# Another order of the first four and the last three batches of an attention block, on four engines

### Which function is being tuned?

```python
x = x + _L0_cond_ref(...)                # mixture of experts
...
xn = ln(x, g_norm)                       # x is (16, 128, 128)
q = (xn @ Wq).reshape(b, n, HEADS, DIM_HEAD).transpose(0, 2, 1, 3)   # 16 heads of 64
kv = xn @ Wkv                            # one key and value head
...
q = l2norm(q) * q_scale
k = l2norm(k) * k_scale
sim = jnp.einsum('bhid,bjd->bhij', q, k) * SCALE
...
sim = sim + attn_bias                    # relative position and null key
...
attn = jax.nn.softmax(sim, axis=-1)
out = jnp.einsum('bhij,bjd->bhid', attn, v)
out = out.transpose(0, 2, 1, 3).reshape(b, n, HEADS * DIM_HEAD)
return ln(out @ Wout, g_out)             # added to x
```

### Which lines change?

The calls in the written-out parts stand in another order on all four engines. No call is added or removed, no call's body changes, and `step(n)` for batches 4 to 14 is the same. Cut to the two ends of the lists:

```diff
@@ -610,76 +610,76 @@
             queries(0, 0)
             keys_values(0)
             biases(1)
+            biases(2)
             normalised_T(1)
-            biases(2)
-            normalised_T(2)
             biases(3)
-            normalised_T(3)
             keys_T(0)
             queries_T(0, 0)
             queries_T(0, 1)
             keys_values(1)
             scores(0, 0)
+            queries(1, 1)
             queries(1, 0)
-            queries(1, 1)
             scores(0, 1)
+            normalised_T(2)
+            queries_T(1, 0)
             probs_T(0, 0)
-            queries_T(1, 0)
-            probs_T(0, 1)
             keys_T(1)
             queries_T(1, 1)
...
                 step(n)
             queries(B - 1, 0)
+            values(B - 3, 0)
+            keys_values(B - 1)
+            probs_T(B - 3, 3)
             queries(B - 1, 1)
-            values(B - 3, 0)
-            probs_T(B - 3, 3)
+            values(B - 3, 1)
             scores(B - 2, 1)
-            keys_values(B - 1)
-            values(B - 3, 1)
+            project(B - 3)
             probs_T(B - 2, 0)
-            project(B - 3)
             queries_T(B - 1, 0)
             keys_T(B - 1)
             probs_T(B - 2, 1)
             scores(B - 1, 0)
             queries_T(B - 1, 1)
+            values(B - 2, 0)
             probs_T(B - 2, 2)
-            values(B - 2, 0)
+            scores(B - 1, 1)
             probs_T(B - 2, 3)
-            scores(B - 1, 1)
             values(B - 2, 1)
...
@@ -934,96 +934,96 @@
                    ACT.Copy).then_inc(one["a_bias"], 1)
 
             normalised_T(0)
+            biases(0)
             squared_queries(0, 1)
             squared_queries(0, 0)
             keys_values(0)
-            biases(0)
             biases(1)
+            norm_seeds(0)
+            biases(2)
+            unit_keys(0)
+            keys_T(0)
+            queries_T(0, 0)
+            biases(3)
+            queries_T(0, 1)
+            keys_values(1)
             token_deviation(NG - 1)
             normalised_T(1)
-            norm_seeds(0)
+            squared_queries(1, 1)
+            squared_queries(1, 0)
+            exps(0, 0)
+            norm_seeds(1)
+            null_probs(0, 0)
             normalised_T(2)
-            unit_keys(0)
-            biases(2)
-            keys_T(0)
-            queries_T(0, 0)
-            queries_T(0, 1)
-            keys_values(1)
-            biases(3)
-            normalised_T(3)
-            squared_queries(1, 0)
...
@@ -1455,176 +1455,176 @@
                                 rstd[:, 3, :].rearrange("p (b o) -> p b o", o=1).to_broadcast([128, GB, H]),
                                 ALU.mult).then_inc(m_xn, 1)
 
-            null_query_weights()
             residual(NG - 1)
             token_sums(NG - 1)
+            null_query_weights()
             centre(NG - 1)
             query_norms(0, 1)
             query_norms(0, 0)
-            variance(NG - 1)
             key_norm(0)
             scaled_norms(0)
-            deviation(NG - 1)
-            normalised(NG - 1)
             inverse_norms(0, 1)
             inverse_norms(0, 2)
             inverse_norms(0, 3)
             unit_queries(0, 0)
             unit_queries(0, 1)
             null_logits(0)
+            variance(NG - 1)
+            biased_null_logits(0)
+            biased_scores(0, 1)
+            biased_scores(0, 0)
+            maxima(0, 1)
+            maxima(0, 0)
+            query_norms(1, 1)
             key_norm(1)
-            biased_null_logits(0)
-            biased_scores(0, 0)
-            biased_scores(0, 1)
-            maxima(0, 0)
-            maxima(0, 1)
-            query_norms(1, 1)
             query_norms(1, 0)
+            scaled_norms(1)
+            biased_scores(0, 2)
+            inverse_norms(1, 1)
+            sums(0, 0)
+            inverse_norms(1, 2)
+            inverse_sums(0, 0)
+            inverse_norms(1, 3)
+            maxima(0, 2)
+            unit_queries(1, 0)
+            unit_queries(1, 1)
             biased_scores(0, 3)
-            sums(0, 0)
-            scaled_norms(1)
-            inverse_sums(0, 0)
-            biased_scores(0, 2)
             sums(0, 1)
-            maxima(0, 2)
-            inverse_norms(1, 1)
+            maxima(0, 3)
             inverse_sums(0, 1)
-            inverse_norms(1, 2)
-            inverse_norms(1, 3)
-            maxima(0, 3)
-            unit_queries(1, 0)
+            null_logits(1)
             probs_T(0, 0)
-            unit_queries(1, 1)
-            null_logits(1)
+            deviation(NG - 1)
+            biased_scores(1, 0)
             sums(0, 2)
             inverse_sums(0, 2)
             biased_null_logits(1)
...
+            inverse_norms(B - 1, 2)
+            maxima(B - 2, 3)
+            inverse_norms(B - 1, 3)
+            inverse_sums(B - 2, 1)
+            unit_queries(B - 1, 0)
             probs_T(B - 2, 0)
-            inverse_sums(B - 2, 1)
-            inverse_norms(B - 1, 1)
-            inverse_norms(B - 1, 2)
-            inverse_norms(B - 1, 3)
-            maxima(B - 2, 3)
-            unit_queries(B - 1, 0)
+            null_logits(B - 1)
             output_sums(B - 3)
-            null_logits(B - 1)
             unit_queries(B - 1, 1)
-            biased_null_logits(B - 1)
             sums(B - 2, 2)
-            output_variance(B - 3)
             inverse_sums(B - 2, 2)
             probs_T(B - 2, 1)
+            output_variance(B - 3)
+            biased_null_logits(B - 1)
+            biased_scores(B - 1, 1)
             biased_scores(B - 1, 0)
+            maxima(B - 1, 1)
             sums(B - 2, 3)
             maxima(B - 1, 0)
             inverse_sums(B - 2, 3)
             probs_T(B - 2, 2)
-            biased_scores(B - 1, 1)
-            maxima(B - 1, 1)
+            sums(B - 1, 0)
             probs_T(B - 2, 3)
-            sums(B - 1, 0)
             inverse_sums(B - 1, 0)
             biased_scores(B - 1, 2)
+            sums(B - 1, 1)
+            maxima(B - 1, 2)
+            inverse_sums(B - 1, 1)
             biased_scores(B - 1, 3)
-            maxima(B - 1, 2)
-            sums(B - 1, 1)
             probs_T(B - 1, 0)
             maxima(B - 1, 3)
-            inverse_sums(B - 1, 1)
+            sums(B - 1, 2)
+            inverse_sums(B - 1, 2)
             output_sums(B - 2)
-            sums(B - 1, 2)
-            output_variance(B - 2)
-            inverse_sums(B - 1, 2)
             probs_T(B - 1, 1)
             sums(B - 1, 3)
             inverse_sums(B - 1, 3)
+            output_variance(B - 2)
...
@@ -1759,53 +1759,53 @@
                 output_scale(n - 2)
 
             squares(NG - 1)
-            value_differences(0)
             null_shifts(0, 0)
             normalised_probs(0, 0)
+            value_differences(0)
+            null_shifts(0, 1)
             normalised_probs(0, 1)
-            null_shifts(0, 1)
+            value_differences(1)
             normalised_probs(0, 2)
+            null_shifts(1, 0)
             normalised_probs(0, 3)
-            value_differences(1)
...
```

More of the change, by code:

```diff
@@ L622, in _ @@
             scores(0, 0)
+            queries(1, 1)
             queries(1, 0)
-            queries(1, 1)
             scores(0, 1)
+            normalised_T(2)
+            queries_T(1, 0)
             probs_T(0, 0)
-            queries_T(1, 0)
-            probs_T(0, 1)
             keys_T(1)
             queries_T(1, 1)
+            scores(1, 0)
+            probs_T(0, 1)
             queries(2, 0)
-            scores(1, 0)
+            queries(2, 1)
+            values(0, 0)
             probs_T(0, 2)
-            values(0, 0)
+            scores(1, 1)
+            probs_T(0, 3)
             keys_values(2)
-            queries(2, 1)
-            probs_T(0, 3)
-            scores(1, 1)
+            normalised_T(3)
             values(0, 1)
+            probs_T(1, 0)
             project(0)
-            probs_T(1, 0)
+            queries_T(2, 0)
+            keys_T(2)
+            queries_T(2, 1)
             probs_T(1, 1)
-            keys_T(2)
-            values(1, 0)
[L645 to L650, removed]
+            keys_values(3)
+            scores(2, 0)
+            queries(3, 0)
+            queries(3, 1)
+            probs_T(1, 2)
+            values(1, 0)
             probs_T(1, 3)
-            keys_values(3)
             scores(2, 1)
@@ L656, in _ @@
             project(1)
+            queries_T(3, 0)
+            keys_T(3)
             probs_T(2, 1)
-            keys_T(3)
-            queries_T(3, 0)
+            scores(3, 0)
             probs_T(2, 2)
             queries_T(3, 1)
-            scores(3, 0)
             for n in range(4, 15):
@@ L950, in _ @@
-            queries_T(0, 1)
-            keys_values(1)
-            biases(3)
-            normalised_T(3)
-            squared_queries(1, 0)
-            squared_queries(1, 1)
-            exps(0, 0)
-            null_probs(0, 0)
+            squared_queries(1, 1)
```

(188 more changed lines are left out.)

### Where does the old version spend its time?

One profiled execution on the slowest core, in us unless ns is written; L12 is line 12 of the kernel. 1 busy time (PEld: TensorE's weight loads), 2 busy tenths in 40 slices (PEclk: granted clock), 3 DMA queues, 4 the chain that ended last, 5 costly groups with the idle time before them and its releaser, 6 DMA issues.

```text
span 318.9 us, 7195 instructions
## 1 busy us (share of the span) xinstructions
PE 279.8 (88%) x1910; PEld 187.3 (59%) x1910; DVE 247.8 (78%) x1157; ACT 214.1 (67%) x823; POOL 143.4 (45%) x270
## 2 busy tenths in 40 slices
PE   2999989998868888799999999999999999997862
PEld 1745647655535555666667566675766756765631
DVE  2459878698786858588988989889898898988830
ACT  2132322222876847679889898898989889898851
POOL 0406063863124143445364563644635547364562
PEclk9999999999996979899999999999999999999998
DMA  8448475040000000000000000000000000000000
GB/s 192 106 107 222 119 150 132 23 114 0 1 2 0 2 3 8 2 9 3 9 10 1 11 0 11 10 3 8 3 9 10 2 10 9 3 8 3 9 9 10
DMA packets 13644, 10.75 MB, mean 34 GB/s; under 512 B 3850, under 2 KB 12706, under 8 KB 13220
## 3 DMA queue, kind: packets, MB, share of 16 engines
q1 hardware_dynamic: 11204, 9.63, 12.2%
q10 hardware_dynamic: 2400, 0.66, 1.0%
HBM read 9.16 MB, written 1.13 MB: 32 GB/s over the span
## 4 chain that ended last, share of the span: by engine, by line
PE 67%; DVE 17%; issue 9%; ACT 2%; POOL 1%; DMA 1%; SPq 0%; POOLq 0%; DVEq 0%; ACTq 0%
PE bk L480 10%; PE bk L494 8%; PE bk L513 8%; PE bq L525 8%; PE bk L564 8%; PE bq L544 6%; PE bq L386 4%; PE bk L368 4%; PE bk L371 4%; DVE ssb L1284 3%; PE bk L475 3%; DVE bk L1284 2%; PE bk L536 2%; DVE pT L1321 1%; DMA cond<-in_cond 1%
## 5 line engine op out<-in xcount | busy, mean ns | idle before, releaser
L804 ACT ACTIVATE pr<-ssb,nm 128x128 f32<-128x128 f32 x256 | 98.8, 389 | 1.5 <-DVE nm L1295 1.4
L1711 POOL TENSOR_TENSOR pr<-pr,rden 128x512 f32<-128x512 f32 x64 | 66.5, 1040 | 44.3 <-DVE rden L1313 44.2
L1284 DVE CUSTOM_DVE_ANT_0 ssb<-bk,bias 128x128 f32<-128x128 f32 x256 | 65.2, 314 | 13.9 <-PE bk L480 13.6
L1321 DVE COPY pT<-bk 128x512 f32<-128x512 f32 x64 | 44.1, 689 | 12.7 <-PE bk L494 12.4
L804 ACT ACTIVATION_READ_ACCUMULATOR pr<-ssb,nm 128x1 f32 x256 | 48.4, 189 | 0.0
L494 PE MATMUL bk<-const,pr 128*128 128x128 f32 x256 | 41.8, 288 | 5.8 <-POOL pr L1711 3.9
L494 PEld LDWEIGHTS bk<-const,pr 128*128 128x128 f32 x256 | 30.0, 146 | 18.1 <-POOL pr L1711 15.0
L564 PE MATMUL bk<-wo,oT 128*128 128x128 f32 x256 | 32.4, 280 | 8.8 <-issue 8.8
L480 PE MATMUL bk<-kT,qT 64*128 64x128 f32 x512 | 37.5, 286 | 0.0
L513 PE MATMUL bk<-pT,kvs 128*64 128x256 f32 x256 | 35.4, 396 | 2.4 <-DVE pT L1321 1.4
L564 PEld LDWEIGHTS bk<-wo,oT 128*128 128x128 f32 x256 | 29.8, 191 | 12.6 <-issue 12.6
(11 more groups left out here) (174 smaller groups left out, 471.7 us busy)
## 6 DMA issues: line engine op xcount, KB each, us to landing
cb<-coef_scratch SPq DMA_DIRECT2D x6, 512.0 KB, 6.6
xa<-in_x SPq DMA_DIRECT2D x4, 256.0 KB, 5.2
cb<-coef_scratch SPq DMA_DIRECT2D x4, 256.0 KB, 4.5
biasr<-relbias_scratch SPq DMA_DIRECT2D x4, 256.0 KB, 4.1
out<-ores SPq DMA_DIRECT2D x16, 64.0 KB, 1.5
wq<-in_L_cond_Wq SPq DMA_DIRECT2D x1, 512.0 KB, 5.0
wo<-in_L_cond_Wout SPq DMA_DIRECT2D x1, 512.0 KB, 6.1
rows<-in_p_rows SPq DMA_DIRECT2D x1, 304.0 KB, 4.9
```

The costliest lines, as they stand in the source:

```text
L804: last = fn(pr[:, g, i, :], ssb[:, g, i, :], ACT.Exp, scale=-1.0, bias=nm[:, m % 2, h:h + 1], accum_out=rsum[:, m % 2, h:h + 1])
L1284: last = v.tensor_tensor_reduce(ssb[:, g, i, :], SB[g % 2][:, i * T:(i + 1) * T], bias[:, h, :], 1.0, 3e38, ALU.add, ALU.min, SB[g % 2][:, ...
L1321: v.tensor_copy(pT[:, g, :], PTB[:]).then_inc(c_pT[g], 1)
L1711: g_.tensor_tensor(pr[:, g], pr[:, g], by_head, ALU.mult).then_inc(e_pn[g], 1)
```

### What were the times without the change?

| what | value |
|---|---|
| median of three runs | 318.57 us |
| the profiled execution, its own time | 320.68 us |
| its span | 318.9 us |
| its mean granted TensorE clock | 0.975 |
| TensorE matmuls busy | 279.8 us (88%) |
| VectorE busy | 247.8 us (78%) |
| ScalarE busy | 214.1 us (67%) |
| GpSimd busy | 143.4 us (45%) |

### What happened to the run time?

Faster: a run takes 2.7% less time than it did.

The kernel took 310.06 us (median of four runs, 308.63 to 312.17) against 319.05 us for the kernel before (four runs, 317.07 to 320.83). The ratio is 0.9731 with a 95% interval of 0.9676 to 0.9786, so 8.6 us less, between 6.8 and 10.3. The forecast was 314.1 us with 310.5 as its lower bound: faster as foreseen, and by nearly twice as much.

The account below looks back on a forecast made before the run. TensorE was taken to set the pace in the middle eleven batches, so only entry and drain could move: 318.6 - 3 - 1 - 0.5, about 314.1 us, range 310.5 to 318.2.

Parts of the forecast that it names:

- The head saves 3 us: Entry, up to batch 0's first keys: residual first and batch 0's norms earlier together save 3 us.
- The 1.1 us for the residual: Head of the chain: putting the last residual before VectorE's 1.13 us null-key weights removes about 1.1 us.
- the 2 us counted for the norms: Query norms to first keys: about 1.7 us against some 4 before, as other work moves later; counted as 2 us.
- The stretch from projection 0 to projection 2: Entry, second part: 7.9 us over two steady batches; the new order wins about 1 us after deferred work's cost.
- The drain: End of the kernel, projection 15 starting at 310.56: an earlier last batch of scores may give 0.5 us.
- The strongest way to be wrong: Batches 1 to 3: deferred work brings another clock dip; 3 us given back, 2 lost, about 321 us; slower 0.06.

### Why was the prediction right in its direction and wrong in its size?

The direction was right, and so was the path: TensorE sets the pace, only the first and the last batches could move, and the ten steady batches did not (131.47 us before, 131.58 after).

The main cause is that TensorE is kept supplied in batches 0 to 2. From the first scores to the projection of batch 2 the kernel takes 48.17 us in place of 57.34 in the recorded executions, and TensorE's idle time in that stretch falls from 10.2 to 6.1 us. About half of the 9.17 us, 4.48 us, is fewer waits at full clock. The other half, 4.69 us, is the clock, which in the recorded execution before fell three times behind waits, and in that after not once. That the clock is a cause and not a sign was shown by leaving the old order as it was and putting useless matmuls into TensorE's waits (5.2 us, an estimate from the length of the same shapes at full clock): the granted clock stayed at 1.00, the same stretch took 52.65 us, and the kernel ran in 315.99 us, 0.9% less than before.

The even split is that of the recorded executions. In run times the useless matmuls brought 2.8 us, about a third of the whole gain of 8.6 us. And the new order makes a dip of the clock rarer, not impossible: of four recorded executions with the same lists up to there, the whole change and three variants of it, two had one dip ahead of projection 0 (the output projection of batch 0), to 0.70 to 0.74 in 3 us windows, and came to that projection about 1 us later.

Point by point:

- *The head saves 3 us* (the residual ahead of the null-key weights, batch 0's norms ahead of the last token group's). Right in kind, a little high: 2.34 us from the last step ahead of the change to the first scores, and 2.0 us when the head alone was changed. The 1.1 us for the residual came: it begins 1.13 us earlier behind that last step. Of the 2 us counted for the norms, 1.2 are left at the first scores.
- *The stretch from projection 0 to projection 2 (projection n is the output projection of batch n), 34.17 us against 26.30 for two steady batches, gives back 1 us.* This is the step that failed. It gave back 6.70 us in the recorded executions (27.47 us are left). The stretch from the first scores to projection 0, for which the sum had no term, gave another 2.47; the first of the three dips, which the prediction counts with the stretch behind projection 0 (110.10 us), lies there, from 95 to 101 us. I took the excess for waits that mostly stay, and saw the granted clock of 0.6 to 0.8 only as something that could get worse. Both halves could be read in the trace of before: from the first scores to projection 2 TensorE idled 10.2 of 57.4 us, and a mean granted clock of 0.88 there makes, as an estimate, 0.12 x 57.4 = 6.9 us of missing clock, part of it in the waits.
- *Which order matters there.* Putting only batch 2's norms and its query and key transposes back behind batch 1's probabilities, on three engines, cost 2.2 us: projection 1 came 15.53 us behind projection 0 instead of 13.33. So of the order's 4.48 us this one place holds about half; the remaining 0.44 us of that stretch, 1.04 us between projections 1 and 2 and 0.8 us ahead of projection 0 were not taken apart.
- *The drain, the last three batches in their new order, gives 0.5 us.* It gave nothing that can be seen: the new order of the first four batches alone, with the old drain, took 309.75 us, against 310.06 with both. The last projection was to come earlier behind that of batch 12; it comes 34.62 us behind it, before 34.82.
- *The strongest way to be wrong, one more dip for 2 us,* did not come in the recorded execution of the whole change. Such a dip came in a variant: with the old place of batch 2's transposes on TensorE alone, the granted clock was 0.50 from 113 to 119 us, and the kernel took 317.17 us.

The median gain, 8.6 us, is smaller than the 12.2 us between the two recorded executions. The kernel before runs at more than one mean clock: 320.27 to 321.70 us at 0.975 to 0.978, and 316.48 to 319.17 us at 0.984 to 0.986. The kernel after varies too: 308.63 us at 0.997 (the recorded execution), 309.31 and 310.80 at 0.991, 312.17 at 0.988. That the faster runs have fewer dips is an inference from the mean clock; no trace of the others was taken.

### What carries over to other kernels?

Where a granted clock below 1 stands behind a wait on the engine that sets the pace, the wait can cost twice: count it together with the stretched matmuls behind it. Test which share is clock by filling the waits with useless matmuls into a free bank; if the kernel gets faster with more work, the clock was on the path. And treat in-order lists on several engines as one schedule: the same old piece cost 2.2 us when put back on all three engines and 7.1 us when put back on one.

### What did the runs show of the hardware?

The granted clock has two levels here: 3 us windows that lie wholly in a dip show 0.50, all others of full pace 1.00, and four 128x128 transposes take 1.06 to 1.12 us at one and 0.60 to 0.66 us at the other. The Trainium skill, on the page "TensorE: Matmul & The Clock Gate" (section "What's actually happening"), has two states, 1.2 and 2.4 GHz, and lets the engine's own activity lift it from the lower to the higher. The trace agrees: the dips stand behind waits, and filling the waits took them away. VectorE is not slowed with it; its copies of 128x512 take 0.68 us in the first dip of before and 0.72 and 0.69 behind it.

The clock does not fall the same way each time. Behind one and the same wait of 1.82 us for batch 1's unit queries the clock was 1.00 in the recorded execution of the kernel after, and in that with batch 2's transposes put back on TensorE alone. It was 0.70 and 0.74 in the two 3 us windows behind it in that with the last three batches in the old order, and 0.71 and 0.72 in that with batch 2's preparation put back on three engines. Counted from the first scores, projection 0 came at 20.70 and 20.86 us without the dip and at 21.87 and 21.81 us with it. In the last three batches, too, the same old order with the same waits of 0.94 and 0.40 us had 1.00 in the recorded execution with the new first four batches, and 0.68 and 0.75 in that with batch 0's head put back as well.

With batch 2's transposes put back on TensorE alone, ScalarE's null probabilities began at 110.83, 1.7 us after their input was there (GpSimd's difference, 108.93 and 0.20 long), behind two copies that do not feed them. The Trainium skill, on the page "TensorE: Matmul & The Clock Gate" (section "Architectural detail: the array is 16× 32×32, not 1× 128×128"), says that ScalarE and VectorE take their queue strictly in order; the trace agrees.
